# A block of layer norm, top-64 frequency attention and a mixture of experts on one core: q and its energies projected ahead of k and v

**Profile.** One profiled execution on the slowest core, in us unless ns is written; L12 is line 12 of the kernel. 1 busy time (PEld: TensorE's weight loads), 2 busy tenths in 40 slices (PEclk: granted clock), 3 DMA queues, 4 the chain that ended last, 5 costly groups with the idle time before them and its releaser, 6 DMA issues.

```text
span 505.4 us, 4876 instructions
## 1 busy us (share of the span) xinstructions
PE 448.7 (89%) x1560; PEld 276.6 (55%) x1560; DVE 407.1 (81%) x802; ACT 218.8 (43%) x334; POOL 185.2 (37%) x86
## 2 busy tenths in 40 slices
PE   2998980799987299999999999999859999999996
PEld 2544540584546177777777777776634444444442
DVE  5999339515965899999999999999999977767673
ACT  3004450242267767777777777777541010100100
POOL 1157000000000398788888888878630000000000
PEclk9999996569997689999999999999979999999999
DMA  8920000000000464444444447776348888989821
GB/s 251 393 100 31 1 1 1 0 1 0 1 1 0 147 162 192 167 186 188 168 181 194 167 177 276 269 278 242 133 175 274 289 314 268 297 290 299 301 68 42
DMA packets 29820, 82.44 MB, mean 163 GB/s; under 512 B 3043, under 2 KB 11875, under 8 KB 29028
## 3 DMA queue, kind: packets, MB, share of 16 engines
q1 hardware_dynamic: 25154, 79.64, 44.0%
q10 hardware_dynamic: 4642, 2.51, 1.7%
HBM read 44.39 MB, written 35.65 MB: 158 GB/s over the span
## 4 chain that ended last, share of the span: by engine, by line
PE 82%; DVE 10%; POOL 3%; issue 2%; ACT 2%; DMA 2%; ACTq 0%; DVEq 0%; POOLq 0%
PE keys_ps L1319 22%; PE wide_ps L1259 13%; PE wide_ps L1261 11%; PE wide_ps L1260 11%; PE keys_ps L1194 5%; PE keys_ps L1117 3%; PE keys_ps L1094 3%; PE wide_ps L1172 2%; PE wide_ps L1094 2%; POOL h2lo L447 2%; DMA wmod_sb<-in_wmod 2%; PE keys_ps L1159 1%; DVE energy L739 1%; DVE top L738 1%; DVE xf L707 1%
## 5 line engine op out<-in xcount | busy, mean ns | idle before, releaser
L458 POOL TENSOR_TENSOR held<-silu,gate 128x1024 f32<-128x1024 f32 x64 | 153.7, 2403 | 35.8 <-ACT gate L596 34.7
L1319 PE MATMUL keys_ps<-hid,wdown_sb 128*128 128x512 f32 x256 | 113.6, 601 | 5.4 <-DVE hid L1037 5.4
L1037 DVE TENSOR_TENSOR hid<-back,gated 128x1024 f32<-128x1024 f32 x64 | 78.0, 1224 | 24.9 <-PE keys_ps L1319 24.1
L593 ACT ACTIVATE silu<-wide_ps,cols_sb 128x1024 f32<-128x1024 f32 x64 | 71.6, 1119 | 33.4 <-PE wide_ps L1261 32.3
L1319 PEld LDWEIGHTS keys_ps<-hid,wdown_sb 128*128 128x128 f32 x256 | 48.5, 193 | 64.0 <-issue 61.8
L596 ACT ACTIVATE gate<-wide_ps,cols_sb 128x1024 f32<-128x1024 f32 x64 | 71.6, 1119 | 16.6 <-PE wide_ps L1261 16.6
L1259 PE MATMUL wide_ps<-h2hi,wup_hi 128*128 128x512 f32 x128 | 57.4, 448 | 5.5 <-POOL h2lo L447 4.9
L447 POOL TENSOR_TENSOR h2lo<-h2t,h2hi 128x512 fp32r<-128x512 f32 x8 | 10.0, 1289 | 124.6 <-ACT h2hi L583 124.6
L1259 PE MATMUL wide_ps<-h2hi,wgate_hi 128*128 128x512 f32 x128 | 51.0, 398 | 0.0
L1261 PE MATMUL wide_ps<-h2lo,wup_hi 128*128 128x512 f32 x128 | 50.9, 397 | 0.0
L1260 PE MATMUL wide_ps<-h2hi,wgate_lo 128*128 128x512 f32 x128 | 50.6, 396 | 0.0
(11 more groups left out here) (215 smaller groups left out, 651.6 us busy)
## 6 DMA issues: line engine op xcount, KB each, us to landing
spill<-held SPq DMA_DIRECT2D x64, 512.0 KB, 2.6
back<-spill SPq DMA_DIRECT2D x64, 512.0 KB, 4.4
x_sb<-in_x SPq DMA_DIRECT2D x8, 256.0 KB, 6.9
tabf_sb<-in_tabf SPq DMA_DIRECT2D x4, 512.0 KB, 8.4
tabi_sb<-in_tabi SPq DMA_DIRECT2D x1, 2048.0 KB, 10.5
gated<-probt SPq DMA_DIRECT2D x4, 512.0 KB, 7.8
out_y<-res ACTq DMA_DIRECT2D x16, 128.0 KB, 2.5
w_raw<-in_wup SPq DMA_DIRECT2D x1, 1024.0 KB, 11.6
```

The lines of the kernel that those rows point to most:

```text
L458: nc.gpsimd.tensor_tensor(held[:, q % RING].rearrange("p s c -> p (s c)"), silu[:, q % 2], gate[:, q % 2], ALU.mult).then_inc(pair_made, 1)
L593: nc.scalar.activation(silu[:, q % 2], wide_ps[0][:, :], ACT.Silu, bias=cols_sb[:, V_UP + k:V_UP + k + 1]).then_inc(silu_ready, 1)
L1037: v.tensor_tensor(hid[:, q % RING].rearrange("p s c -> p (s c)"), back[:, q % BACK].rearrange("p s c -> p (s c)"), gated[:, 2 * CH * n:2 * ...
L1319: last = mm(into[s], wdown_sb[:, k], hid[:, q % RING, s], start=(k == 0), stop=(k == KT - 1))
```

**Starting point.**

| | us |
|---|---|
| median of 3 runs | 508.77 (508.28 to 510.06) |
| the profiled execution, its own time | 507.24 |
| span of that execution | 505.4 |
| busy: TensorE, VectorE, ScalarE, GpSimd | 448.7, 407.1, 218.8, 185.2 |
| TensorE busy from 80 to 90 us, granted clock 0.50 | 0.00 of 10.00 |
| VectorE busy from 80 to 90 us | 9.04 of 10.00 |

**Computes.**

```python
q = proj(query, Wq, bq)                      # 16 heads of width 8
k = proj(query, Wk, bk)
v = proj(query, Wv, bv)
q_freq = jnp.fft.rfft(q, axis=2)             # 513 frequencies
k_freq = jnp.fft.rfft(k, axis=2)
v_freq = jnp.fft.rfft(v, axis=2)
q_energy = jnp.abs(q_freq).mean(axis=-1)
_, idx = jax.lax.top_k(q_energy, 64)
attn_score = (q_top.real * k_top_freq.real).sum(-1) / (D_HEAD ** 0.5 + eps)
attn = jax.nn.softmax(attn_score, axis=-1)[..., None]
q_mean_freq = q_freq.mean(axis=2, keepdims=True)
out_freq = jnp.broadcast_to(q_mean_freq, (B, N_HEADS, F_q, D_HEAD))
src = (attn * v_top.real).astype(out_freq.dtype)
out_freq = out_freq.at[bi, hi, idx].set(src)
out_time = jnp.fft.irfft(out_freq, n=L_q, axis=2)
...
x = x + ga * attention(h)
h = _layernorm(x, axis=-1) * (1 + cb) + sb
x = x + gb * experts(h)                      # 64 experts, silu(up) * gate, grouped routing
```

**Modification.** The projections are split in two passes. The first projects q alone in all 8 units, over four PSUM banks, and sums the magnitudes; VectorE now copies q. The top-64 selection comes right behind it. The second pass projects k and v: ScalarE copies both out of PSUM, GpSimd multiplies k by q out of SBUF, TensorE sums the products. The mean of q is no longer summed from q itself: ScalarE sums xf and TensorE projects the sum. GpSimd's split of the up and gate weights stands behind its 8 products; the raw weights take another place in SBUF and are loaded when the folds are done. Around that, the first layer norm is shared between VectorE and ScalarE, the order of the first loads changes, the modulation products stand behind six of the first transform's products, and the first column of xf is scaled and shifted in one instruction out of PSUM.

```diff
+        qf = put(stage(r_q), "qf", [P, B, 2, NRE[0]])
         vf = put(stage(r_vf), "vf", [P, B, NF])
-        s = stage(r_of)
+        s = stage(r_xn)
         w_raw = [put(s, f"w_raw{i}", [P, KT, P]) for i in range(2)]
         of = put(stage(r_of), "of", [P, B, 2, HALF])
         s = stage(r_yf)
@@ -167,6 +167,8 @@
         e2 = put(s, "e2", [P, 2, NRE[0]])
...
+        spare = put(s, "spare", [P, HALF])
         s = stage(r_yf)
...
+            load_x(0)
+            load_x(1)
+            load_table(0)
+            sp.dma_start(wmod_sb[:, :], wmod).then_inc(ld_mod, 16)
+            load_x(2)
+            load_table(1)
+            load_x(3)
+            load_table(2)
+            load_table(3)
             sp.dma_start(cst_sb[:, :], cst).then_inc(ld_cst, 16)
...
+            sp.wait_ge(plus_ready, AH)
+            sp.wait_ge(minus_ready, AH)
             for i, w in enumerate((wup, wgate)):
                 sp.dma_start(w_raw[i][:, :, :], w.rearrange("d (k n) -> d k n", k=KT)).then_inc(raw_loaded[i], 16)
...
 
             for a in range(AH):
                 pool.wait_ge(xn_ready, a + 1)
+                pool.wait_ge(xn_act, a + 1)
                 nc.gpsimd.tensor_tensor(fold[:, 1, a, :].rearrange("p (b d) -> p b d", b=B),
...
+            for i in range(2 * B):
+                b, par = i // 2, i % 2
+                n = NRE[par]
+                pool.wait_ge(k_kept, i + 1)
+                pool.wait_ge(e2_ready, i + 1)
+                if i >= 2:
+                    pool.wait_ge(qk_sums, i - 1)
+                nc.gpsimd.tensor_tensor(prodqk[:, par, 0:n], kf[:, par, 0:n], qf[:, b, par, 0:n],
+                                        ALU.mult).then_inc(prod_ready, 1)
 
             split(0, w_raw[0][:, :, :], wup_hi[:, :, :], wup_lo[:, :, :])
             split(1, w_raw[1][:, :, :], wgate_hi[:, :, :], wgate_lo[:, :, :])
...
                 act.wait_ge(var_ready, n + 1)
                 nc.scalar.activation(lns[:, 5], lns[:, 4], ACT.Sqrt).then_inc(std_ready, 1)
 
+            act.wait_ge(ld_c, 32)
+            nc.scalar.activation(sc[:, :], cols_sb[:, V_C:V_C + B], ACT.Silu).then_inc(sc_done, 1)
+            nc.scalar.activation(scb[:, :, :], cols_sb[:, V_C:V_C + B].unsqueeze(2).broadcast_to([P, B, P]),
+                                 ACT.Silu).then_inc(scb_done, 1)
+
+            def normalise(i, a):
+
+                if i >= 1:
+                    act.wait_ge(xn_act, i)
+                    act.wait_ge(xn_ready, i)
+                std(i)
+                if i == AH:
+                    act.wait_ge(raw_lo, 2)
+                act.wait_ge(shift_ready, i + 1)
+                for b in range(2):
+                    for s, t in enumerate((a, a + AH)):
+                        ins = nc.scalar.activation(xn[:, t, b, :], x_sb[:, b, t, :], ACT.Identity,
+                                                   scale=lns[:, 5, b, s:s + 1], bias=lns[:, 7, b, s:s + 1])
+                ins.then_inc(xn_act, 1)
+
             for a in range(AH):
-                std(a)
...
+                normalise(a, a)
+                if a == 2:
+                    act.wait_ge(mod_mm, 1)
+                    nc.scalar.copy(mods[:, :, :], bank[6][:, 0:6 * B].rearrange("p (m b) -> p m b", b=B))
+                    nc.scalar.copy(gval[:, :], bank[7][:, :]).then_inc(mod_read, 1)
...
             for b in range(B):
-                act.wait_ge(fwd_ready, 2 * b + 1)
-                act.wait_ge(mod_read, 2)
-                nc.scalar.activation(xf[:, b, 0, :], bank[2 * b][:, :], ACT.Copy,
+                act.wait_ge(fwd_ready, 2 * b + 2)
+                act.wait_ge(gains_ready, 1)
+                nc.scalar.activation(xf[:, b, 1, :], bank[2 * b + 1][:, :], ACT.Copy,
                                      scale=camod[:, 0, b:b + 1]).then_inc(xf_act, 1)
...
             for i in range(2 * B):
-                b, par = i // 2, i % 2
-                n = NRE[par]
                 act.wait_ge(q_mm, i + 1)
-                nc.scalar.activation(qf[:, b, par, 0:n], bank[par][:, 0:n], ACT.Copy,
-                                     accum_out=acc[:, 0, b, par:par + 1])
-                nc.scalar.activation(qf[:, b, par, n:HALF], bank[par][:, n:HALF], ACT.Copy,
-                                     accum_out=acc[:, 1, b, par:par + 1]).then_inc(q_kept, 1)
                 if i >= 2:
                     act.wait_ge(e2_ready, i - 1)
-                nc.scalar.activation(sq[:, par, :], bank[par][:, :], ACT.Square).then_inc(sq_ready, 1)
+                nc.scalar.activation(sq[:, i % 2, :], bank[i % 4][:, :], ACT.Square).then_inc(sq_ready, 1)
                 if i >= 1:
                     magnitude(i - 1)
             magnitude(2 * B - 1)
+
+            for i in range(2 * B):
+                b, par = i // 2, i % 2
+                n = NRE[par]
+                act.wait_ge(k_mm, i + 1)
+                if i >= 2:
+                    act.wait_ge(prod_ready, i - 1)
+                nc.scalar.copy(kf[:, par, 0:n], bank[par][:, 0:n]).then_inc(k_kept, 1)
+                act.wait_ge(v_mm, i + 1)
+                nc.scalar.copy(vf[:, b, par * NRE[0]:par * NRE[0] + n], bank[2 + par][:, 0:n]).then_inc(v_kept, 1)
+                if i >= 1:
+                    act.wait_ge(acc_ready, i)
+                nc.scalar.activation(spare[:, 0:n], xf[:, b, par, 0:n], ACT.Copy, accum_out=acc[:, 0, b, par:par + 1])
+                nc.scalar.activation(spare[:, n:HALF], xf[:, b, par, n:HALF], ACT.Copy,
+                                     accum_out=acc[:, 1, b, par:par + 1]).then_inc(acc_ready, 1)
             act.wait_ge(ld_sel, 16)
             nc.scalar.copy(exp_sel[:, :], sel_sb[0:BH, S_EXP:S_EXP + B * P]).then_inc(sel_ready, 1)
+            act.wait_ge(qmean_mm, 1)
+            nc.scalar.activation(qmean[:, :, :], bank[4][:, 0:2 * B].rearrange("p (r b) -> p r b", b=B), ACT.Copy,
+                                 scale=1.0 / NF).then_inc(qmean_ready, 1)
 
...
             act.wait_ge(qmean_ready, 1)
-            act.wait_ge(raw_lo, 2)
...
-            def ln_apply(n, a):
-                dve.wait_ge(std_ready, n + 1)
+            def ln_shift(i):
+
+                dve.wait_ge(std_ready, i + 1)
+                if i >= 1:
+                    dve.wait_ge(xn_ready, i)
+                    dve.wait_ge(xn_act, i)
                 link(v.reciprocal(lns[:, 5], lns[:, 5]))
-                for b in range(B):
+                v.scalar_tensor_tensor(out=lns[:, 7], in0=lns[:, 6], scalar=-1.0, in1=lns[:, 5],
+                                       op0=ALU.mult, op1=ALU.mult).then_inc(shift_ready, 1)
+
+            def ln_apply(a):
+
+                for b in range(2, B):
                     for s, t in enumerate((a, a + AH)):
                         ins = v.tensor_scalar(xn[:, t, b, :], x_sb[:, b, t, :], lns[:, 6, b, s:s + 1],
                                               lns[:, 5, b, s:s + 1], ALU.subtract, ALU.mult)
                 ins.then_inc(xn_ready, 1)
 
             def modulation():
-                dve.wait_ge(mod_mm, 1)
-                v.tensor_copy(mods[:, :, :], bank[6][:, 0:6 * B].rearrange("p (m b) -> p m b", b=B))
-                link(v.tensor_copy(gval[:, :], bank[7][:, :]))
-                dve.sem_inc(mod_read, 1)
+                dve.wait_ge(mod_read, 1)
                 v.tensor_scalar(camod[:, 0, :], mods[:, 1, :], 1.0, None, ALU.add)
                 v.tensor_scalar(camod[:, 1, :], mods[:, 4, :], 1.0, None, ALU.add)
-                v.tensor_scalar(sal[:, :], mods[:, 0, :], float(L), None, ALU.mult)
+                link(v.tensor_scalar(sal[:, :], mods[:, 0, :], float(L), None, ALU.mult))
...
+            def fold_plus(a):
+
+                dve.wait_ge(xn_ready, a + 1)
+                dve.wait_ge(xn_act, a + 1)
+                v.tensor_tensor(fold[:, 0, a, :].rearrange("p (b d) -> p b d", b=B),
+                                xn[:, a], xn[:, a + AH], ALU.add).then_inc(plus_ready, 1)
+
             for a in range(AH):
                 dve.wait_ge(ld_x[a], 32)
-                ln_stats(a)
-                ln_apply(a, a)
-                dve.wait_ge(xn_ready, a + 1)
-                v.tensor_tensor(fold[:, 0, a, :].rearrange("p (b d) -> p b d", b=B),
-                                xn[:, a], xn[:, a + AH], ALU.add).then_inc(plus_ready, 1)
-                if a == 1:
-                    modulation()
-
+                ln_moments(a)
+                if a >= 1:
+                    fold_plus(a - 1)
+                ln_variance(a)
+                ln_shift(a)
+                ln_apply(a)
+            fold_plus(AH - 1)
+
+            modulation()
             dve.wait_ge(ld_w, 32)
...
             for b in range(B):
-                dve.wait_ge(fwd_ready, 2 * b + 2)
-                v.tensor_scalar(xf[:, b, 1, :], bank[2 * b + 1][:, :], camod[:, 0, b:b + 1], None,
+                dve.wait_ge(fwd_ready, 2 * b + 1)
+                v.scalar_tensor_tensor(out=xf[:, b, 0, 0:1], in0=bank[2 * b][:, 0:1], scalar=camod[:, 0, b:b + 1],
```

(241 more changed lines are left out.)

**After the run.** The edit saved 1.5% of the run time.

The changed kernel took 501.69 us (median of 4 runs, 500.43 to 502.87), the kernel before 509.39 us (508.28 to 510.06, 4 runs). The ratio is 0.985, 95% interval 0.9813 to 0.9888: about 7.7 us faster. The profiled execution has a span of 498.6 us (505.4 before).

A forecast was written before the change was run, and what follows sets the result against it. Up to the spreading, a chain across engines was taken as the bound: selection some 15 us sooner, 4 to 5 us added by the split, spreading near 82 in place of 91.19, 9 us gained. Forecast 499 us, range 491 to 504.

The forecast's parts named there:

- The first transform ends near 43 us in both, TensorE being its limit.: Start of the kernel: the first transform should still end near 43 us after the change, limited by TensorE.
- A one-column add of VectorE stands 4.00 us beside GpSimd's subtraction and holds everything back until 48.0 us, 5 us after the first q product; this goes.: Start of the q pass: an SBUF-fed add stands 4.00 us beside GpSimd's 4.50 us subtraction, holding everything until 48.0 us.
- GpSimd is idle at that time, so the stall is gone.: After the first transform, near 43 us: GpSimd is then idle, so VectorE's 4.00 us stall disappears.
- The q pass costs 3.5 us per pair of units, and the selection starts near 60.: q pass: 3.5 us per pair, 14 us for four, about 3 us more; selection near 60, some 15 us sooner.
- The selection still takes about 12 us.: Top-64 selection: still about 12 us, to 72.5, followed by a softmax of 3.5 us.
- The way to no gain that the prediction feared: GpSimd's products delay the selection's rounds some 5 us, two 4.5 us subtractions stand in the softmax, start 1 us slower: 509.5 us.
- The k and v pass ends near 74, one to two us behind the selection.: k and v pass: at most 4.1 us per pair on TensorE, 16.4 in all, from near 57 to near 74.
- The split then holds up the scaling of the softmax's weights, 4 to 5 us.: Softmax: GpSimd's split begins as the weights are scaled SBUF to SBUF; waiting out a subtraction adds 4 to 5 us.
- The spreading starts near 82 in place of 91.19, 9 us gained.: Spreading of the attention weights: starts near 82 us in place of 91.19, a gain of 9 us.
- Behind it nothing changes but possibly the clock.: After the spreading: all later work starts earlier by the chain's gain; only the granted clock may change.
- If the softmax isn't blocked, up to 6 us come back by the clock.: After TensorE's gap, formerly 17 us with clock 0.50: an unblocked softmax shortens it, returning up to 6 us more.

**Why the prediction was right, and which of its steps missed.**

The main cause: the 8 projections of k and v and their sums no longer stand ahead of the top-64 selection. They ran on TensorE, ScalarE and GpSimd while VectorE searched, for 12 us in which TensorE had been idle. With everything else of the change in place but the selection made to wait for k and v, the kernel took 511.98 us, 0.6% slower than before; with the overlap it took 501.69, 1.5% faster. The top-64 selection starts at 60.63 us in place of 75.40.

- *The first transform ends near 43 us in both, TensorE being its limit.* It held: the first q product starts at 43.28 us, and at 43.02 before.
- *A one-column add of VectorE stands 4.00 us beside GpSimd's subtraction and holds everything back until 48.0 us, 5 us after the first q product; this goes.* It went, but the reading of its cost was wrong. VectorE did stand for 4.00 us, but TensorE had products of its own meanwhile and idled 1.83 us. With GpSimd's split of the weights moved out of the way in the kernel before and nothing else changed, the time from the first q product to the selection fell by 1.23 us, and the whole time did not change clear of noise (510.16 us, ratio 1.0, interval 0.9965 to 1.0035). The prediction took the length of a waiting instruction for its cost to the chain. The sum did not suffer, since it was made forward from the start of the q pass and not by taking 5 us off.
- *GpSimd is idle at that time, so the stall is gone.* That was half the story. The changed kernel also reads that column out of PSUM, and with the split put back to its old place the column still took 0.22 us beside a 4.51 us subtraction. Reading it from PSUM is enough to free it; the kernel then took 499.42 us.
- *The q pass costs 3.5 us per pair of units, and the selection starts near 60.* It started at 60.63, 17.35 us after the first q product.
- *The selection still takes about 12 us.* It took 12.04 us, as before (12.03). The way to no gain that the prediction feared, GpSimd's products holding up the selection's rounds, did not come: each round's two long instructions took 0.69 and 0.67 us beside them as before.
- *The k and v pass ends near 74, one to two us behind the selection.* The last sum ended at 74.35, and VectorE waited 1.31 us for it.
- *The split then holds up the scaling of the softmax's weights, 4 to 5 us.* Right in kind, about twice too large: the subtraction had begun 2.2 us before the scaling, and the scaling took 2.57 us for 0.48, so 2.09 us were lost. With the split held back until the weights are scaled it took 0.48 us, and the kernel 499.2 us, though over the whole kernel that difference is within the intervals. The Trainium skill, page "SBUF — State Buffer", section "Who interferes with whom", states that a VectorE instruction in a two-port mode, which a scaling such as this can enter, contends with GpSimd for a shared pair of ports, and that whoever issues first has it for the whole instruction. The trace agrees: the scaling ended 0.28 us behind the subtraction's end at 80.05.
- *The spreading starts near 82 in place of 91.19, 9 us gained.* It started at 80.48, 10.71 us gained.
- *Behind it nothing changes but possibly the clock.* This step failed: 3.9 us of the 10.71 were lost behind the spreading in the profiled executions. One part is not the clock: a table load of 1.28 us for the square root, which before had run in ScalarE's idle time, came behind the wait for VectorE's variance, and TensorE waited 1.08 us. Why it stands there is open: the change gives the instruction that needs it two more waits ahead of it, and no run took them away. Two parts go with the lower clock, which was granted for longer: 0.76 us in the last 48 products of the output projection (8.03 us in place of 7.27) and 1.38 in the first 36 products of the down projection (18.57 in place of 17.19). These two are not shown to come from the change. With only GpSimd's split moved in the kernel before, the same products took 7.94 and 17.95 us; the split held back in the changed kernel gave 7.18 and 18.38. The last 0.7 us, 0.29 in the spreading and 0.41 ahead of the routing, have no cause shown. Nor are the losses the overlap's: with the selection made to wait for k and v, 3.75 us were lost there too.
- *If the softmax isn't blocked, up to 6 us come back by the clock.* With the split held back until the weights are scaled TensorE idled 3.19 us, and the granted clock was at 0.50 from 80 to 90 us all the same.

The forecast of 499 us was a gain of 9 to 10; the measured one was 7.7. The mechanism of the larger part was right. That the number came so near is partly luck: the gain at the spreading was 1.7 us larger than forecast, and 3.9 us that the sum did not hold were lost behind it.

**What to carry to other kernels.**

Ask which engine a long serial search on one engine leaves idle, and let the search wait only for the inputs that it reads: here q alone, while k and v run beside it. A stalled instruction costs what the bounding engine idles, not its own length, so look for the idle time of that engine in the same stretch before giving the stall a price (here 4.00 us of standing, 1.83 us of TensorE's idle time, 1.23 us gained by removing it). Work moved off one stretch lands beside another: before placing GpSimd's long instructions, look for VectorE instructions on the critical path that are fed only from SBUF, or feed those from PSUM, as the one-column instruction here, which took 0.22 us beside a subtraction that had held its SBUF form up for 4.00.

**What the runs showed of the hardware beyond that.**

Not every VectorE instruction fed only from SBUF waited for GpSimd. The rounds of the search, MAX8 and MATCH_REPLACE8 on 64 x 513 elements, took 0.69 and 0.67 us alone, beside the products and beside the 4.5 us subtraction alike (the last in the kernel before with GpSimd's split moved behind the sums over the heads). A scaling of one column (64x1, L807 of the changed kernel) took 0.15 us within the subtraction, while one of 8 columns lost 0.87 us beside a cast of GpSimd in that other kernel, and one of 513 columns 2.09 us.

The granted clock of TensorE came back late. Stretches of the changed kernel (PE, PEld, DVE, ACT, POOL busy us, then the granted clock, DMA share, GB/s):

```profile
70.00:80.00 10.00, 4.77 (x22) 2.63 (x20) 6.97 (x14) 5.60 (x17) 7.55 (x5) 0.83 0.00 0
80.00:90.00 10.00, 9.29 (x25) 6.63 (x26) 5.81 (x13) 2.84 (x6) 6.60 (x3) 0.50 0.00 1
90.00:100.00 10.00, 10.00 (x39) 8.49 (x39) 2.50 (x5) 3.08 (x6) 0.00 (x0) 0.50 0.01 2
100.00:110.00 10.00, 10.00 (x45) 6.17 (x44) 1.29 (x2) 2.34 (x4) 0.00 (x0) 0.98 0.00 0
```

After an idle time of 5.28 us it ran at the lower level (0.50, that is 1.2 GHz) through two stretches in which TensorE was 93% and 100% busy by the records, and only then at 2.4 GHz. Before, with 16.9 us idle, the two stretches from 90 to 110 us were at 0.50 and 0.54. A shorter gap did not bring the clock back sooner: from the first product after the gap, at 80.48 and at 91.19 us, it took until 100 to 102 us after the change and 108 to 110 before, some 20 and 18 us.
